# A graph network step on one core: lane one-hots, sparse weights and biases made in another way

### What does this kernel compute?

```python
h    = x @ w0
agg0 = segment_sum(edge_weight[:, None] * h[src], dst)
x1   = layernorm(x + relu(agg0 + b0))
agg1 = segment_sum(edge_attr, dst)
hid  = relu(concatenate([x1, agg1], axis=1) @ W1.T + b1)      # 256 hidden
out  = layernorm(x1 + hid @ W2.T + b2)
```

### Which lines change?

VectorE makes only a plain one-hot of a tile's lanes, `lane_hot`, with two buffers, and ScalarE multiplies it by each of the three weight parts into `lanes`; a new semaphore tells TensorE and VectorE when they are there. The weighted one-hots of the sparse groups are made by VectorE in one instruction per group, where ScalarE made them in four. In the dense layers one bias product covers all the blocks of a unit, where each block had one.

```diff
@@ -384,6 +384,7 @@
         rows = sbuf("rows", [P, ROWS_RING, SLOTS, D])
         head_attr = sbuf("head_attr", [P, HEAD_ATTR_RING, SLOTS, D])
         onehot = sbuf("onehot", [P, 2, SLOTS, NEAR])
+        lane_hot = sbuf("lane_hot", [P, 2, P], BF16)
         weighted = sbuf("weighted", [P, 2, SLOTS, NEAR])
         attr_onehot = sbuf("attr_onehot", [P, 2, SLOTS, NEAR])
         staged = sbuf("staged", [P, 2, 3, D])
@@ -528,6 +529,7 @@
         gathered = [sem(f"gathered{i}") for i in range(ROWS_RING)]
         onehot_ready = sem("onehot_ready")
         weighted_ready = sem("weighted_ready")
+        lanes_ready = sem("lanes_ready")
         near_ready = sem("near_ready")
         near_copied = sem("near_copied")
         place_ready = sem("place_ready")
@@ -876,6 +878,13 @@
                                 local_s[:, i, :].unsqueeze(2).to_broadcast([P, SLOTS, NEAR]), ALU.is_equal
                                 ).then_inc(onehot_ready, 1)
 
+            def weigh(i):
+
+                dve.wait_ge(onehot_ready, i + 1)
+                V.tensor_tensor(weighted[:, i % 2, :, :], onehot[:, i % 2, :, :],
+                                weight_s[:, i, :].unsqueeze(2).to_broadcast([P, SLOTS, NEAR]), ALU.mult
+                                ).then_inc(weighted_ready, 1)
+
             def make_place(i):
 
                 wait(dve, group_ready, i - 1)
@@ -1100,9 +1109,8 @@
                 t = tile_seq[k]
                 g, s = t // SLOTS, t % SLOTS
                 wait(dve, tile_ready, first_piece[max(0, k - TILE_RING + 1)])
-                V.scalar_tensor_tensor(lanes[:, k % TILE_RING, :, :],
-                                       ramp[:, 0:P].unsqueeze(1).to_broadcast([P, PARTS, P]), lane_t[:, g, s:s + 1],
-                                       parts_t[:, :, g, s:s + 1].to_broadcast([P, PARTS, P]), ALU.is_equal, ALU.mult)
+                wait(dve, lanes_ready, k - 1)
+                V.tensor_scalar(lane_hot[:, k % 2, :], ramp[:, 0:P], lane_t[:, g, s:s + 1], None, ALU.is_equal)
                 n = nodes_of_tile(t) * BLOCKS
                 V.tensor_scalar(keys[:, k % TILE_RING, 0:n], ramp[:, 0:n], key_t[:, g, s:s + 1], None, ALU.is_equal
                                 ).then_inc(keys_ready, 1)
@@ -1210,12 +1218,18 @@
             made = 0
             bases = attr_bases = None
             shift_for = shifts_of(dve)
+            dve.wait_ge(first_weight_loaded, 16)
+            weigh(0)
             dve.wait_ge(area_zeroed, 1)
             for i in range(SLOTS_ALL):
                 if i + 1 < NS:
                     make_onehot(i + 1)
                 if i < NS:
                     make_place(i)
+                if i + 1 < NS:
+                    if i + 1 == EARLY:
+                        dve.wait_ge(weight_ready, SLOTS)
+                    weigh(i + 1)
                 if i - 7 in unit_at:
                     norm_1(unit(unit_at[i - 7]))
                 if i - 2 in unit_at:
@@ -1355,13 +1369,15 @@
             S.dma_start(plane_w[0:TAIL, MAIN:], weight_tail).then_inc(weight_loaded, 16)
             act.preload_act_table(ACT.Sqrt)
 
-            def weigh(i):
-
-                act.wait_ge(onehot_ready, i + 1)
-                for s in range(SLOTS):
-                    ins = S.activation(weighted[:, i % 2, s, :], onehot[:, i % 2, s, :], ACT.Copy,
-                                       scale=weight_s[:, i, s:s + 1])
-                ins.then_inc(weighted_ready, 1)
+            def make_lanes(k):
+
+                t = tile_seq[k]
+                g, s = t // SLOTS, t % SLOTS
+                act.wait_ge(keys_ready, k + 1)
+                for r in range(PARTS):
+                    ins = S.activation(lanes[:, k % TILE_RING, r, :], lane_hot[:, k % 2, :], ACT.Copy,
+                                       scale=parts_t[:, r, g, s:s + 1])
+                ins.then_inc(lanes_ready, 1)
 
             def copy_near(i):
 
@@ -1416,8 +1432,6 @@
             for k in range(2):
                 ins = S.activation(area[:, k, :], zero[:, 0:1].to_broadcast([P, AREA]), ACT.Copy)
             ins.then_inc(area_zeroed, 1)
-            act.wait_ge(first_weight_loaded, 16)
-            weigh(0)
             for sb, dram in ((w0_sb[:, :], w0), (w1_sb[:, :, :], w1), (b1_sb[:, :], b1), (w2_sb[:, :, :], w2)):
                 S.dma_start(sb, dram).then_inc(params_loaded, 16)
             for r in range(PARTS):
@@ -1471,12 +1485,9 @@
                 wait(act, chunk_placed, products_before[c])
                 S.activation(chunk_staged[:, :], chunk_ps[:, 0:D], ACT.Copy).then_inc(chunk_copied, 1)
 
+            laned = 0
             shift_for = shifts_of(act)
             for i in range(SLOTS_ALL):
-                if i + 1 < NS:
-                    if i + 1 == EARLY:
-                        act.wait_ge(weight_ready, SLOTS)
-                    weigh(i + 1)
                 if i < NS:
                     copy_near(i)
                 if i == 0:
@@ -1515,9 +1526,15 @@
                     for k in range(*tiles_in[i]):
                         if k == 0:
                             act.wait_ge(shifts_ready, 1)
+                        while laned < min(TILES, k + 2):
+                            make_lanes(laned)
+                            laned += 1
                         if k in first_of_half:
                             act.wait_ge(A_zeroed, first_of_half[k])
                         copy_tile(k, shift_for(tile_seq[k]))
+                        while laned < min(TILES, k + TILE_RING):
+                            make_lanes(laned)
+                            laned += 1
                 if i - 1 in unit_at:
                     deviate(0, unit(unit_at[i - 1]))
                 if i - 6 in unit_at:
@@ -1617,6 +1634,7 @@
             def tile(k):
 
                 pe.wait_ge(keys_ready, k + 1)
+                pe.wait_ge(lanes_ready, k + 1)
                 for piece, (node, n) in enumerate(pieces(tile_seq[k])):
                     v = first_piece[k] + piece
                     if v >= TILE_BANKS:
@@ -1643,14 +1661,18 @@
                 if lo < hi == PAIRS:
                     ins.then_inc(chunk_ready, 1)
 
+            def bias_of_blocks(layer, n):
+
+                return bias_parts[:, layer, :].unsqueeze(1).to_broadcast([P, n, D])
+
             def z(u):
 
                 wait(pe, sums_added, u.need)
                 wait(pe, s_ready[1], u.through)
+                T.matmul(u.ps[0][:, 0:u.nb * P], unit_rows[:, :], bias_of_blocks(0, u.nb), start=True, stop=False)
                 for c in range(u.nb):
                     to = u.ps[0][:, c * P:(c + 1) * P]
-                    T.matmul(to, unit_rows[:, :], bias_parts[:, 0, :], start=True, stop=False)
-                    ins = T.matmul(to, u.sums0[:, c * P:(c + 1) * P], w0_sb[:, :], start=False, stop=True)
+                    ins = T.matmul(to, u.sums0[:, c * P:(c + 1) * P], w0_sb[:, :], start=False, stop=(c == u.nb - 1))
                 ins.then_inc(z_ready, 1)
                 for k in range(HALVES):
                     if apart(u, k):
@@ -1681,12 +1703,12 @@
             def y(u):
 
                 pe.wait_ge(hT_ready, HALVES * u.before + HALVES)
+                T.matmul(u.ps[4][:, 0:u.nb * P], unit_rows[:, :], bias_of_blocks(1, u.nb), start=True, stop=False)
                 for c in range(u.nb):
                     to = u.ps[4][:, c * P:(c + 1) * P]
-                    T.matmul(to, unit_rows[:, :], bias_parts[:, 1, :], start=True, stop=False)
                     for k in range(HALVES):
                         ins = T.matmul(to, u.hT[:, k, c * P:(c + 1) * P], w2_sb[:, k, :], start=False,
-                                       stop=(k == HALVES - 1))
+                                       stop=(c == u.nb - 1 and k == HALVES - 1))
                 ins.then_inc(y_ready, 1)
 
             for i in range(SLOTS_ALL):
```

### What does the profiler show before the change?

One profiled execution on the slowest core, in us unless ns is written; L12 is line 12 of the kernel. 1 busy time (PEld: TensorE's weight loads), 2 busy tenths in 40 slices (PEclk: granted clock), 3 DMA queues, 4 the chain that ended last, 5 costly groups with the idle time before them and its releaser, 6 DMA issues.

```text
span 1410.3 us, 42353 instructions
## 1 busy us (share of the span) xinstructions
PE 1261.6 (89%) x14442; PEld 892.9 (63%) x14442; DVE 1001.7 (71%) x3458; ACT 777.6 (55%) x2349; POOL 1053.3 (75%) x1073
## 2 busy tenths in 40 slices
PE   3578899998898999999999999999999999999775
PEld 2355567665666766666676676675676677768554
DVE  5797678887765886568868676867767866774344
ACT  7836455656463565545646565655655655654332
POOL 7777777777777777777777777777777777777771
PEclk9556999999999999999999999999999999999988
DMA  6476756555555555555533334343343433334431
GB/s 202 121 200 184 209 170 173 159 159 150 159 155 151 153 161 161 148 161 157 152 110 107 106 112 115 112 110 109 106 113 107 111 109 110 106 110 117 116 110 31
DMA packets 217719, 190.87 MB, mean 135 GB/s; under 512 B 25347, under 2 KB 183025, under 8 KB 217505
## 3 DMA queue, kind: packets, MB, share of 16 engines
q1 hardware_dynamic: 181908, 116.05, 27.8%
q0 software_dynamic: 34144, 70.00, 19.0%
q10 hardware_dynamic: 1452, 2.10, 0.5%
HBM read 181.64 MB, written 6.40 MB: 133 GB/s over the span
## 4 chain that ended last, share of the span: by engine, by line
PE 42%; POOL 27%; issue 11%; DMA 7%; DVE 6%; ACT 5%; SPq 3%; ACTq 1%; DVEq 0%
POOL rows L801 27%; PE chunk_ps L1641 11%; PE tile_ps L1626 11%; DMA rows<-in_x_dram,src_s 4%; PE near_ps L1601 3%; DMA head_attr<-in_attr_dram 2%; PE near_ps L1613 2%; PE dense_ps L1661 2%; PE group_ps L1591 2%; PE dense_ps L1688 2%; PE dense_ps L1678 2%; PE group_ps L1581 2%; SPq L697 1%; PE dense_ps L1653 1%; ACT weighted L1362 1%
## 5 line engine op out<-in xcount | busy, mean ns | idle before, releaser
L801 POOL DMA_INDIRECT rows<-in_x_dram,src_s x1067 | 1052.2, 986 | 326.2 <-issue 316.8
L1387 ACT ACTIVATE big<-tile_ps 128x294 f32 (+3 forms) x716 | 312.4, 465 | 211.4 <-PE tile_ps L1626 178.7
L1626 PE MATMUL tile_ps<-keys,lanes 128*128 128x392 bf16 (+3 forms) x2148 | 403.8, 321 | 26.2 <-DVE keys L1107 14.2
L1362 ACT ACTIVATE weighted<-onehot,weight_s 128x32 f32<-128x32 f32 x1068 | 255.1, 310 | 178.6 <-DVE onehot L875 172.2
L1641 PE MATMUL chunk_ps<-big 128*64 128x128 f32 x4508 | 332.7, 284 | 0.0
L1103 DVE SCALAR_TENSOR_TENSOR lanes<-ramp,lane_t,parts_t 128x384 bf16<-128x384 f16 x496 | 301.6, 608 | 7.2 <-PE tile_ps L1626 6.7
L1641 PEld LDWEIGHTS chunk_ps<-big 128*64 128x64 f32 x4508 | 241.9, 138 | 91.9 <-issue 91.9
L1626 PEld LDWEIGHTS tile_ps<-keys,lanes 128*128 128x128 bf16 x2148 | 179.2, 100 | 184.4 <-issue 79.8
L1118 DVE TENSOR_TENSOR big<-big,tile_ps 128x98 f32 x473 | 156.0, 330 | 142.3 <-ACT big L1387 132.0
L1371 ACT ACTIVATE staged<-near_ps 128x256 f32<-128x256 f32 (+1 forms) x267 | 113.1, 424 | 193.2 <-PE near_ps L1613 187.0
L1128 DVE TENSOR_TENSOR area<-area,group_ps 128x128 f32 (+11 forms) x267 | 86.5, 324 | 180.2 <-PE group_ps L1591 178.7
(11 more groups left out here) (206 smaller groups left out, 1072.2 us busy)
## 6 DMA issues: line engine op xcount, KB each, us to landing
attr_sb<-in_attr_dram SPq DMA_DIRECT2D x1032, 64.0 KB
head_attr<-in_attr_dram SPq DMA_DIRECT2D x124, 256.0 KB
rows<-in_x_dram,src_s POOLq DMA_INDIRECT x1067
big<-in_x_dram SPq DMA_DIRECT2D x13, 448.0 KB
out_dram<-hT SPq DMA_DIRECT2D x30, 192.0 KB
attr_sb<-in_attr_dram SPq DMA_DIRECT2D x8, 256.0 KB
plane_i<-in_dst_dram ACTq DMA_DIRECT2D x1, 780.0 KB, 6.5
plane_i<-in_src_dram SPq DMA_DIRECT2D x1, 780.0 KB, 6.6
```

Of the source, the lines that this page charges most:

```text
L801: pool.indirect_dma_start(rows[:, i % ROWS_RING, c, :], None, x, bass.IndirectOffsetOnAxis(ap=src_s[:, i, c:c + 1], axis=0)).then_inc(gath ...
L1362: ins = S.activation(weighted[:, i % 2, s, :], onehot[:, i % 2, s, :], ACT.Copy, scale=weight_s[:, i, s:s + 1])
L1387: S.activation(A[:, half_of[c], :, bass.ds(at + (node + skip), n - skip)], product[:, :, skip:n], ACT.Copy).then_inc(tile_copied, 1)
L1626: ins = T.matmul(tile_ps[v % TILE_BANKS][:, 0:n * BLOCKS], lanes[:, k % TILE_RING, r, :], keys[:, k % TILE_RING, node * BLOCKS:(node + n) ...
```

### How long did it take before?

| what | before |
|---|---|
| time, median of 3 runs | 1408.05 us |
| profiled execution, its time and its span | 1412.1 us, 1410.3 us |
| TensorE matmuls, busy | 1261.6 us (89%) |
| GpSimd, busy | 1053.3 us (75%) |
| VectorE, busy | 1001.7 us (71%) |
| ScalarE, busy | 777.6 us (55%) |
| 700 to 900 us: TensorE, VectorE, ScalarE, GpSimd busy | 193.16, 144.31, 110.87, 152.14 us |
| 1200 to 1300 us: the same | 95.76, 68.57, 56.78, 76.11 us |
| chain that ended last, by engine | PE 42%, POOL 27%, issue 11%, DMA 7%, DVE 6%, ACT 5% |

### What happened to the run time?

Slower: a run takes 1.1% more time than it did.

The kernel takes 1424.01 us (median of 4 runs, 1423.44 to 1426.4) where it took 1407.91 us in the same session: a ratio of 1.0109, 95% interval 1.0093 to 1.0126. It is slower by about 15 us.

What follows compares the result with a forecast made beforehand. The prediction took GpSimd's row of gathers as the bound. Up to 8 us gained from the gathers' waits, some 5 us lost to new waits and disturbed gathers, and an unchanged tail gave 1409 us, range 1398 to 1430 us.

Steps and rivals of the forecast that it cites:

- no change: Whole kernel's time: the same as before within 0.3%, given a chance of 0.42, against 0.25 faster and 0.33 slower.
- A loss that was put ten times too low: Tile loop and gathers: new waits and narrow compares on VectorE disturbing gathers were to lose some 5 us.
- The gathers bound the kernel, and freeing other engines gains little: GpSimd's row of 1067 gathers: faster compute could recover only 8.2 us of buffer waits, plus something in the tail.
- ScalarE's work per tile, 1.6 us: ScalarE in the tile loop: 1.44 copies at 465 ns plus three lanes, in series, 1.6 us per tile.
- TensorE's 0.8 us of products per tile: TensorE in the tile loop: a tile's products took 0.81 us, 403.8 us over 496 tiles.
- Five row buffers smooth the bursts, so the new waits cost some 5 us: Between GpSimd and TensorE: tile bursts use much of TensorE's room, buffers smooth them; some 5 us lost, narrow compares included.
- Narrow compares on VectorE disturb the gathers: VectorE beside GpSimd's gathers: 496 narrow compares were to disturb gathers, a loss within the same some 5 us.
- The way to the other side: Tile loop: ScalarE's chain delays TensorE 0.15 us per tile, 74 us, about 45 absorbed; near 1435 us; slower had chance 0.33.

### Why was the prediction right in its range and wrong in its sum?

The main cause of the measured outcome is the three lane products per tile on ScalarE. They make TensorE late for the tiles, TensorE falls behind by all five row buffers, and GpSimd, whose last gather starts about 31 us before the end in either kernel, waits 60.7 us instead of 8.2 us for a buffer. With two of the three products left out, and every wait and buffer kept, the time was 1382.9 us and that wait 8.2 us. With the lanes back on VectorE in one wide instruction, and the rest of the change in place, it was 1407.8 us, the time of before. The time rose by no more than 15 us because the gathers themselves became shorter in the same change, by 28.7 us in all. The kernel with one lane product was 26 us faster than before; by the ratios, the two further products then cost 43 us.

That 1424.0 us lies inside the range of 1398 to 1430 us is in part luck. The forecast was 1409 us, and no change was held likelier than slower (0.42 against 0.33). A loss that was put ten times too low and a gain that was not in the sum stood against each other.

- **The gathers bound the kernel, and freeing other engines gains little: right.** The sparse weights moved to VectorE and the merged biases together, without the lanes, measured a ratio of 0.9992.
- **ScalarE's work per tile, 1.6 us: right.** It measured (484.3 + 303.7) / 496 = 1.59 us. The size of one lane product was put at 310 ns; it is 394 ns, but those in a row overlap, and the busy time per product is 325 ns, close to what was taken. TensorE's 0.8 us of products per tile was right too. The Trainium skill, "ScalarE: Activation LUTs", section "What ACT_TABLE_LOAD costs", gives 186 ns + 0.833 ns per element for one activation, 93 ns more for a per-partition scale, and 93 ns of overlap back to back. By that page an estimate for 128 elements is 386 ns for one and 293 ns for each that follows in a row. The trace agrees with both: one lasts 394 ns, and the three of a tile are busy for 976 ns (484.3 us over 496 tiles), which leaves 291 ns for each of the other two.
- **Five row buffers smooth the bursts, so the new waits cost some 5 us: this step failed.** GpSimd's waits for buffers rose by 52.5 us, and only 12.9 us of that came off its issue gaps. The step weighed ScalarE's work by its share of the span (forecast 70%, measured 66%), and the buffers against bursts. But ScalarE, VectorE and TensorE wait for one another within each tile. In a stall read from the timeline, ScalarE makes lanes ahead of a copy that was ready, VectorE's addition waits for that copy, and its next one-hot comes behind the addition. TensorE's idle time in front of tile products rose from 26.2 to 94.1 us, more than its whole room, 44.8 us of waiting for rows over the span. Keeping ScalarE's work but making a tile's lanes ready after the first product gave 1402.7 us: about 19 us of the 43 us are ScalarE's time, about 24 us the longer way to the lanes.
- **Narrow compares on VectorE disturb the gathers: the wrong sign.** The 496 new compares came in place of 496 wide products, and the gathers fell from 986 to 959 ns, 28.7 us over 1067 of them. That was not in the sum at all. With the wide products back they were at 985 ns, with everything else of the change kept.
- **The way to the other side was named rightly**, and it is what happened: ScalarE's chain makes TensorE wait 0.15 us per tile, 74 us, of which some 45 us are absorbed, and the time ends near 1435 us. TensorE's idle time in front of tile products rose by 67.9 us, 0.14 us per tile; with two of the three lane products left out it was 33.8 us in all, where the kernel before had 26.2. The rise was absorbed by 28.9 us less idle time in front of gathered rows and 24.7 us less busy time, 53.6 us together. So the sum of this rival was the better one, and both of its terms were a little off.

What is open: why the gathers are longer beside the wide product. Three narrow products per tile on VectorE left them at 974 ns, between the two, in a kernel of 1396.5 us. Nothing more was tried on it. Nor was it run whether ScalarE's order in a tile, lanes ahead of a copy that is ready, matters by itself, or whether more buffers for the lanes would win the time back.

### What carries over to other kernels?

Work moved to an idle engine is not free when that engine stands in a loop with the one that bounds: count the time per turn of the loop and in what order the engine's queue takes it, not the engine's share of the span. When the bound is a queue of gathers with a few buffers, read its own two numbers first, the time of one gather and its waits for buffers; here they moved by -29 and +53 us in one change, and the time showed only what was left of the two. Add up the waits of the engine in the loop against its room as well: here that sum, made ahead of the run, came within 11 us. Try the parts of a change alone, since the part that gains can hide in the one that loses.

### What did the runs show of the hardware?

A gather issued by GpSimd lasted 945 to 947 ns by its median in every kernel, but VectorE's work beside it made some of them longer. Setting the start and end of each gather against VectorE's instructions in the traces: before, 221 of 1067 took over 1.0 us, after 112, and with three narrow products 170; of the gathers during which VectorE had nothing under way (124, 106 and 79 of them) none did. The narrow instructions with one input lengthened some too: of the 76 gathers after that met nothing else of VectorE's, 13 took over 1.0 us. Of those before that met a wide product, and often other work with it, 30% did.

The Trainium skill, "SBUF — State Buffer", section "SBUF: two separate sides", says that GpSimd writes the descriptors of its DMAs over a port pair which it shares with VectorE. By it, VectorE takes the pair in instructions of a 2-port mode, and in those with two inputs in SBUF against a GpSimd instruction that reads SBUF; whoever starts first holds it for the whole instruction. The trace agrees that VectorE's instructions lengthen the gathers; no run here shows the port itself, or the mode in which an instruction ran.
